# First attention of a four-stage tower: the causal mask written into the score banks by ScalarE instead of added by mask products

## The edit

ScalarE copies a three-block tile (zeros, mask, mask, in bf16) into both banks of an area before the first-pass scores, and the scores are accumulated onto it. The mask products of that pass are gone, except that PE writes the tile by a product for the first two pairs of the first batch. The second pass keeps its mask products; its flags change. GpSimd makes the new tile at the start.

```diff
+        seed_mask = sb("seed_mask", [P, 3, P], BF16)
...
+                pool.memset(seed_mask[:, 0, :], 0.0).then_inc(S["consts"], 1)
...
+                pool.wait_ge(S["consts"], 16)
+                for block in range(1, 3):
+                    pool.tensor_copy(seed_mask[:, block, :], causal[:]).then_inc(S["consts"], 1)
...
+                def seed_area(area_of_pair):
+
+                    act.copy(area_of_pair[:, :, 0:3 * P],
+                             seed_mask[:].rearrange("p (o n) k -> p o (n k)", o=1).to_broadcast([P, 2, 3 * P])
+                             ).then_inc(S["seeded"], 1)
+
                 def iteration(b, u, k):
                     v = 1 - u
+
+                    def seed(p):
+
+                        if stages(b, 0, LAST):
+                            act.wait_ge(S["mx_done"], PAIRS * b + p - 1)
+                            seed_area(area[p % 2])
+
                     if isinstance(b, int) and b == 0:
                         late_copies()
+                    seed(2)
                     if stages(b + 1, 0, LAST):
                         act.wait_ge(S["xT_mm"], b + 2)
                         wait(act, S["v_mm"], b + 1)
                         act.copy(xT.rearrange("p c t -> p (c t)"), misc[1]).then_inc(S["xT_done"], 1)
+                    seed(3)
                     if stages(b - 2, 0, LAST):
                         act.wait_ge(S["xt2_mm"], b - 1)
                         act.copy(x2T.rearrange("p c t -> p (c t)"), misc[0]).then_inc(S["xt2_done"], 1)
+                    seed(4)
+                    seed(5)
+                    seed(6)
                     if stages(b + 1, 0, LAST):
                         act.wait_ge(S["k_mm"], b + 2)
                         wait(act, S["stk_k"], 16 * SLOTS6 * (b + 1))
                         act.copy(qkp[1][:, 0].rearrange("p c t -> p (c t)"), misc[1]).then_inc(S["kh_done"], 1)
+                    seed(7)
...
                             act.activation(probs[:, p], area[p % 2][:, :, 0:3 * P], ACT.Exp).then_inc(S["exp_done"], 1)
+                    if stages(b + 1, 1, LAST):
+                        for i in range(2):
+                            act.wait_ge(S["exp_done"], PAIRS * b + 7 + i)
+                            seed_area(area[i])
...
-                    if p < 2:
-                        wait(pe, S["exp_done"], PAIRS * b - 1 + p)
-                    else:
-                        pe.wait_ge(S["mx_done"], PAIRS * b + p - 1)
+                    wait(pe, S["seeded"], PAIRS * b + p - 1)
                     for i in range(2):
                         hd = 2 * p + i
                         dst = area[p % 2][:, i, :]
+                        if isinstance(b, int) and b == 0 and p < 2:
+                            pe.matmul(dst[:, 0:3 * P], identb[:], seed_mask[:].rearrange("p n k -> p (n k)"), start=True, stop=True)
                         pe.matmul(dst[:, 0:T], stackq[0:ROWS, u, hd, P:T], stackk[0:ROWS, u, hd, :],
-                                  start=True, stop=False)
-                        pe.matmul(dst[:, P:T], identb[:], causal[:], start=False, stop=True)
-                        pe.matmul(dst[:, T:T + P], stackq[0:ROWS, u, hd, 0:P], stackk[0:ROWS, u, hd, 0:P],
-                                  start=True, stop=False)
-                        mm = pe.matmul(dst[:, T:T + P], identb[:], causal[:], start=False, stop=True)
+                                  start=False, stop=True, skip_group_check=True)
+                        mm = pe.matmul(dst[:, T:T + P], stackq[0:ROWS, u, hd, 0:P], stackk[0:ROWS, u, hd, 0:P],
+                                       start=False, stop=True, skip_group_check=True)
                     mm.then_inc(S["sn_mm"], 1)
```

More of the change, by code:

```diff
@@ L325, in tower_kernel @@
             stk_q stk_k sn_mm mxn_done mx_done mneg_done mT_mm mT_done mrow
-            st_mm exp_done pv_mm oa_done ot1_mm rr_done on_done ot2_mm oT_done wo_mm
+            seeded st_mm exp_done pv_mm oa_done ot1_mm rr_done on_done ot2_mm oT_done wo_mm
             hbo_done h1_done stat2 mv2 veps2 rstd2 xn_done xt2_mm xt2_done lg_mm gl_done ge_done g_step hsum_done rk_mm xslot_done
@@ L487, in _ @@
                     spread_row(dst, name, S["w_in"])
-                sp.wait_ge(S["consts"], 15)
+                sp.wait_ge(S["consts"], 18)
                 sp.wait_ge(S["set_done"], 1)
@@ L638, in _ @@
                 pool.iota(cand[:], pattern=[[1, 1]], base=0, channel_multiplier=1).then_inc(S["consts"], 1)
-                pool.wait_ge(S["consts"], 12)
+                pool.memset(seed_mask[:, 0, :], 0.0).then_inc(S["consts"], 1)
+                pool.wait_ge(S["consts"], 13)
                 pool.affine_select(out=before[:], in_=before[:], compare_op=ALU.is_ge, fill=1.0, base=0,
@@ L1019, in candidates @@
                 def candidates():
-                    dve.wait_ge(S["consts"], 15)
+                    dve.wait_ge(S["consts"], 18)
                     dve.tensor_single_scalar(cand_e[:], cand[:], EXPERTS - 1, op=ALU.bitwise_and).then_inc(S["p_const"], 1)
@@ L1823, in shifted_scores @@
                         pe.matmul(dst[:, 0:T], stackk[0:ROWS + 1, u, hd, 0:P], stackq[0:ROWS + 1, u, hd, :],
-                                  start=True, stop=False)
-                        pe.matmul(dst[:, 0:P], causal[:], identb[:], start=False, stop=True)
+                                  start=True, stop=True, skip_group_check=True)
+                        pe.matmul(dst[:, 0:P], causal[:], identb[:], start=False, stop=True, skip_group_check=True)
                         pe.matmul(dst[:, T:T + P], stackk[0:ROWS + 1, u, hd, P:T], stackq[0:ROWS + 1, u, hd, P:T],
-                                  start=True, stop=False)
-                        mm = pe.matmul(dst[:, T:T + P], causal[:], identb[:], start=False, stop=True)
+                                  start=False, stop=True, skip_group_check=True)
+                        mm = pe.matmul(dst[:, T:T + P], causal[:], identb[:], start=False, stop=True, skip_group_check=True)
                     mm.then_inc(S["st_mm"], 1)
@@ L1875, in iteration @@
                         pe.wait_ge(S["wT_done"], WT_STEPS + 3)
-                        pe.wait_ge(S["consts"], 15)
+                        pe.wait_ge(S["consts"], 18)
                         pe.wait_ge(S["ones_done"], 2)
```

## The program it belongs to

```python
x = layernorm(h)                                   # (8, 256, 256)
q, k, v = heads(x @ Wq.T), heads(x @ Wk.T), heads(x @ Wv.T)
attn = (q * 16 ** -0.5) @ k.T                      # (8, 16, 256, 256)
attn = where(causal_mask, -inf, attn)
h = h + merge(softmax(attn) @ v) @ Wo.T + bo
```

## The kernel as it stood

| | |
|---|---|
| time, median of 3 runs | 772.52 us (771.33 to 777.4) |
| the profiled execution | 770.59 us, span 768.8 us |
| mean granted clock of TensorE | 0.974 of full |
| PE busy | 704.0 us (92%) |
| VectorE busy | 443.6 us (58%) |
| ScalarE busy | 358.0 us (47%) |
| GpSimd busy | 129.7 us (17%) |
| first attention, its first-pass scores (L1809) | first start at 34.4 us, last at 219.6 us |

### Profiler output for the unedited kernel

How to read it: one execution, slowest core, us unless ns; L and a number is a source line. 1 busy time by engine, 2 the same in 40 slices (tenths; PEclk the granted TensorE clock), 3 DMA queues, 4 the chain that set the end, 5 groups by cost and what they waited for, 6 DMA issues and landing times.

```text
span 768.8 us, 16222 instructions
## 1 busy us (share of the span) xinstructions
PE 704.0 (92%) x5713; PEld 576.6 (75%) x5713; DVE 443.6 (58%) x1129; ACT 358.0 (47%) x613; POOL 129.7 (17%) x166
## 2 busy tenths in 40 slices
PE   5597999999989999999999999998899999999855
PEld 4466878887768999999999999996566656665433
DVE  3567688888674442354222232232768988877686
ACT  2242464345534121221221222222998999989735
POOL 2010113232132210000000200201462234011100
PEclk9899999999999999999999999999999999999975
DMA  6989266356637566555555655581864467435002
GB/s 167 178 163 272 41 94 103 78 83 91 107 129 274 176 208 228 196 157 192 178 178 192 207 178 192 170 202 45 119 104 74 58 110 109 57 51 61 1 15 96
DMA packets 70839, 102.54 MB, mean 133 GB/s; under 512 B 8416, under 2 KB 58600, under 8 KB 70640
## 3 DMA queue, kind: packets, MB, share of 16 engines
q1 hardware_dynamic: 67376, 93.15, 51.5%
q0 software_dynamic: 3136, 8.40, 4.2%
q10 hardware_dynamic: 256, 0.07, 0.0%
HBM read 63.75 MB, written 12.58 MB: 99 GB/s over the span
## 4 chain that ended last, share of the span: by engine, by line
PE 63%; DVE 16%; ACT 7%; DMA 6%; issue 5%; POOL 1%; ACTq 0%; SPq 0%; DVEq 0%; POOLq 0%
PE psum L2102 18%; PE psum L2153 18%; DVE arena L1345 8%; DMA arena<-arena 5%; PE psum L1782 4%; PE psum L2045 3%; PE psum L1806 2%; PE psum L2060 2%; ACT arena L841 2%; PE psum L2074 1%; PE psum L2051 1%; DVE arena L1198 1%; POOL w0T L703 1%; PE psum L2130 1%; PE psum L2336 1%
## 5 line engine op out<-in xcount | busy, mean ns | idle before, releaser
L2102 PEld LDWEIGHTS psum<-arena 128*128 128x128 f32 x1248 | 144.9, 192 | 2.1 <-issue 0.3
L2102 PE MATMUL psum<-arena 128*128 128x128 f32 x1248 | 146.1, 276 | 0.1
L2153 PE MATMUL psum<-arena 128*128 x624 | 141.3, 380 | 0.8 <-DVE arena L1491 0.8
L870 ACT ACTIVATE arena<-psum,arena 128x128 f32<-128x128 f32 x156 | 44.5, 368 | 194.7 <-PE psum L2102 115.1
L2153 PEld LDWEIGHTS psum<-arena 128*128 128x128 f32 x624 | 115.7, 190 | 15.2 <-issue 1.2
L1473 DVE TENSOR_SCALAR arena<-psum,arena 128x128 f32<-128x128 f32 x156 | 44.0, 344 | 80.9 <-PE psum L2102 68.2
L2060 PE MATMUL psum<-arena 96*128 96x256 bf16 x512 | 74.9, 274 | 9.1 <-ACT arena L840 5.7
L1345 DVE TENSOR_TENSOR arena<-arena 128x1024 f32<-128x1024 f32 x64 | 79.9, 1315 | 4.5 <-ACT arena L840 2.6
L2060 PEld LDWEIGHTS psum<-arena 96*128 96x128 bf16 x512 | 44.3, 97 | 44.0 <-ACT arena L841 14.4
L703 POOL DMA_INDIRECT w0T<-yg,pos x32 | 37.4, 1169 | 222.5 <-DMA yg<-arena 176.2
L1491 DVE TENSOR_TENSOR arena<-psum,arena 128x256 f32<-128x256 f32 x39 | 16.6, 425 | 96.5 <-PE psum L2153 96.5
(11 more groups left out here) (308 smaller groups left out, 1176.8 us busy)
## 6 DMA issues: line engine op xcount, KB each, us to landing
arena<-in_L_ffn_w_dram SPq DMA_DIRECT2D x47, 1024.0 KB, 5.0
arena<-arena SPq DMA_DIRECT2D x192, 128.0 KB, 5.1
arena<-xg SPq DMA_DIRECT2D x39, 128.0 KB, 2.0
yg<-arena SPq DMA_DIRECT2D x39, 128.0 KB, 1.7
out_dram<-arena SPq DMA_DIRECT2D x8, 256.0 KB, 2.1
xg<-zeros SPq DMA_DIRECT2D x9, 128.0 KB, 2.7
arena<-in_x_dram SPq DMA_DIRECT2D x8, 128.0 KB, 3.2
arena<-in_L_ffn_b_dram SPq DMA_DIRECT2D x1, 1024.0 KB
```

The lines of the kernel that those rows point to most:

```text
L870: ins = act.activation(hidT[:, v, c, :], psum[:, 2 * v, c * P:(c + 1) * P], ACT.Relu, bias=b1c[:, v, c:c + 1])
L2102: mm = pe.matmul(psum[:, 2 * v + c // HALF, (c % HALF) * P:(c % HALF + 1) * P], w1b[:, i % W1_BUFS, d, c * P:(c + 1) * P], xtT[:, v, d, :] ...
L2153: mm = pe.matmul(y_bank, hidT[:, u, c, :], w2s[:, one(e), c, :].rearrange("p o n -> p (o n)"), start=(c == 0), stop=(c == HC - 1))
```

## Forecast, written ahead of the run

The prediction took each batch to follow its first pass, slowed by the round of reduction, copy and products and by ScalarE's order: +1.4 us a batch after the PE saving, +11 us over eight batches, 783.5 us, between 776 and 791.

## On the chip

Change in run time: +1.6%.

The changed kernel takes 784.77 us (median of 10 runs, 782.77 to 790.68), the kernel before 772.79 us (10 runs, 768.72 to 777.4). The ratio is 1.0161 with a 95% interval of 1.013 to 1.0193: slower by 12 us, against the 11 us forecast. The profiled execution took 787.94 us, 3 us above the median, with a span of 786.1 us and a mean granted clock of 0.955 (0.974 before); the profiled execution of before lay 2 us under its median. So the two spans lie 17 us apart, 5 us more than the medians. Part of this is not of the change: the second attention, whose code is the same in both, took 190.4 us in the one trace (its first product at 534.8, its last at 725.2 us) and 193.3 us in the other (549.2 to 742.5).

A forecast was written before the change was run, and what follows sets the result against it.

The forecast's parts named there:

- The forecast loop: Each batch is one loop through the first pass of scores: what that pass gains or loses, the batch gains or loses.
- The relief: First pass: 32 mask products a batch removed, 0.06 us each back to back, so 1.8 us of PE a batch.
- nearly all on the chain: Claim that nearly all of the 1.8 us of PE mask products a batch lay on the chain.
- way to the other side: Copies and hand-overs hide in ScalarE's 5.4 us idle; half the PE saving, 0.9 us a batch, shows: 765 us; over 1% faster: 0.07.
- The order: ScalarE runs in order: the last pair's copy stands behind the 0.58 us key copy, which waits for 1.8 us of products.
- One round of a score area: First pass: 0.96 reduction, 0.8 copy, 0.35 products, about 0.45 hand-overs: 2.55 us, 1.3 a pair against 0.96 by VectorE alone.
- laid out at 12.8 us: First pass from 137.2: key products at 144.1, last copy until 147.3, last pair until 147.8, end at 150.0, not 148.65.
- +1.4 us a batch over eight batches: Net loss of each batch after the PE saving, from the later end of the first pass; +11 us in all.

## Review

### Why the prediction was right, and where its terms were off

**The main cause.** In the first pass of scores (the one whose row maxima VectorE takes) the scores of each pair from the third on now wait for a ScalarE copy of 0.81 us that can itself only start when VectorE has reduced the pair two before. With the same waits and order but the copy cut to 16 columns (0.18 us) the kernel took 770.4 us; with the full copy it takes 784.8 us, before the change 772.8 us. The length of that copy in the hand-over from reduction to scores is the whole loss. Two runs say what it is not: the same copies made into a spare tile, with PE waiting for none, took 773.9 us, so it is not ScalarE's load; and the kernel without mask products and without copies took 770.8 us, so it is not that PE became too sparse. Nor is it the clock by itself: at a mean granted clock of 0.965 the kernel with the short copy took 770.0 and 770.5 us, the changed one 782.8 to 784.5 us.

**The forecast loop held.** The forecast laid one pass out: everything after the first pass follows from its end, so the batch gains or loses what the pass does. Over batches four to eight the pass went from 11.15 to 12.73 us in the mean and a batch from 24.89 to 26.60 us, so 1.6 us of loss in the pass came back as 1.7 us a batch. In the four of them that ran wholly at full clock a batch lost 1.50 us, close to the forecast 1.4.

**How near the total came is partly luck.** The time, 784.8 us, stands 1.3 us from the forecast 783.5. But the forecast had eight equal losses and no term for the clock or for transfers, and in the profiled executions the eight batches lost +1.6, +5.7, -2.0, four times about 1.5 and +2.5 us, 13.9 together. Another 2.9 us lay in the second attention, which the change does not touch (190.4 us before, 193.3 after, and 193.3 too in the kernel with the copies made into a spare tile).

**The relief is small.** The forecast set 1.8 us of PE work a batch, nearly all on the chain, against the copies. By itself, with the mask products left out and no copies, the relief brings the pass only 0.5 us (11.37 to 10.84), because VectorE's reductions, 0.955 us each for eight pairs with 1.6 us of other work between them, are next in line. It brings the kernel no measurable time (770.8 us, ratio 0.9987, interval 0.9958 to 1.0016), although the first attention's last maxima came 6.2 us earlier in the trace; why that is lost behind the first attention stays open. The forecast's way to the other side was that copies and hand-overs hide in ScalarE's idle time and half the PE saving shows, for 765 us; with no copy at all the kernel does not get there. The step "nearly all on the chain" was true of the trace before and no measure of what its removal gives.

**The order was named rightly.** The forecast said that the last pair's copy stands behind the key copy, which waits for the key products. With that one copy moved ahead of the key copy the kernel took 777.9 us, 6.9 us less than the changed kernel; a steady batch took 25.31 us (99.18 to 225.72 us over five) instead of 26.60. The remaining 5 us lie in part in the shorter waits of the other pairs (a steady batch 0.42 us over the one before the change) and in part in the first batch, whose pass took 14.02 instead of 11.20 us. The two shares aren't independent: with the tiny copy the order costs little (0.50 us of wait), since what stands in line is short.

**The sizes that were off.**
- One round of a score area (reduction, copy, products, back to the reduction) was put at 2.55 us: 0.96 + 0.8, and 0.8 for products and hand-overs. On one area the reductions start 2.39 us apart (145.15 to 147.54), and the hand-overs around the copy are 0.02 and 0.06 us: the reduction from 145.15 ends after 0.97 us and the copy starts at 146.14; it ends at 146.94 and the product starts at 147.00. From there to the next reduction it is 0.54 us, so products and hand-overs together took 0.62 us.
- The pass of that batch was laid out at 12.8 us and took 13.20. Most of the 0.4 us stands ahead of the key products, which start 7.19 us in where 6.9 was forecast. The first reduction comes 1.37 us after the first product (1.12 before); VectorE was at an earlier batch's expert ranks until 144.65, 0.50 us before it starts.
- "+1.4 us a batch over eight batches" was too smooth. The second batch alone lost 5.7 us (its maxima were copied at 77.72 instead of 70.42 us, the first batch's at 47.34 instead of 45.76), and the third gave 2.0 us back. In these windows of the kernel before (first fence) and of the changed one (second fence), the columns are busy time and count of each engine, granted clock, DMA share and GB/s:

```profile
60.00:75.00 15.00, 13.48 (x106) 11.23 (x104) 12.14 (x22) 4.42 (x8) 0.00 (x0) 1.00 1.01 285
80.00:220.00 140.00, 135.61 (x1504) 111.73 (x1501) 111.64 (x308) 67.06 (x103) 38.22 (x46) 1.00 0.54 97
220.00:245.00 25.00, 21.58 (x225) 17.83 (x226) 11.87 (x55) 10.91 (x20) 6.17 (x7) 0.93 0.48 165
```

```profile
60.00:75.00 15.00, 10.27 (x61) 7.70 (x52) 7.55 (x11) 7.40 (x11) 0.00 (x0) 0.66 0.84 279
80.00:220.00 140.00, 122.06 (x1244) 96.43 (x1243) 108.47 (x299) 95.34 (x143) 33.92 (x43) 1.00 0.50 83
220.00:245.00 25.00, 19.56 (x177) 15.06 (x176) 14.26 (x45) 13.40 (x19) 6.17 (x7) 0.80 0.45 115
```

From 80 to 220 us the granted clock is full (1.00) in both: the loss of 1.5 us in each of the four batches there has nothing to do with the clock. The eighth batch, which lost 2.5 us, ends at 236.79 us, and from 220 to 245 us the clock was 0.80 after the change against 0.93 before.

At 60 to 75 us it was 0.66 against 1.00. PE, waiting for a transfer and for copies, had been busy for 0.68 us from 60 to 62 and 0.83 us from 62 to 64, and from 64 to 72 us the clock was 0.50. The second batch's key products (L1810) ran in it, and one group of transposes (L1917); first their rows, then the key products of the same batch in the kernel before:

```profile
64.63 1.91 PE L1917 MATMUL psum<-ident,arena 128*128 128x128 f32 x8
...
69.68 3.73 PE L1810 MATMUL psum<-arena,w0T 128*128 128x256 f32 x8
```

```profile
64.91 1.94 PE L1782 MATMUL psum<-arena,w0T 128*128 128x256 f32 x8
```

The key products took 1.8 us longer, and the transposes 0.9 us longer than in a batch at full clock (1.04 us): by these rows some 2.7 of the second batch's 5.7 us are the clock's, an estimate. The kernel with the last copy moved kept 1.00 in this window, and its second batch took 25.5 us against 30.4. The 2.0 us given back by the third batch are a transfer: the one behind the second batch's maxima took 6.67 us before and 3.59 us after the change, while the third batch's own pass lost 1.1 us (11.27 to 12.37). In the chains:

```profile
70.81 6.67 DMA arena<-arena
```

```profile
78.11 3.59 DMA arena<-arena
```

The Trainium skill bears on the sums in two places. "Perfetto Trace Analysis", section Tensor Engine Instruction (MATMUL, LD_WEIGHTS), says that ScalarE's queue is strictly first in, first out; by that rule the last pair's copy cannot pass the key copy ahead of it, and the trace agrees: it starts at 153.51, behind the key copy of 153.03, though its reduction was done by 152.13. "PSUM — Partial Sum Buffer", section Specifications (TRN2), gives 0.83 ns per element for a ScalarE copy of 2-byte elements into PSUM. The copies here write 4-byte elements; between 16 columns (0.18 us) and 768 (0.81 us) the traces show 0.84 ns a column, so nearly all of the copy's cost is its width.

The same page of the Trainium skill, section The four PSUM rules, says that a product without `start` adds to what ScalarE wrote only where the bank's written-bits are still set, and that ScalarE doesn't set them. That bears on the changed flags of the second pass, whose last score product no longer has `start=True`; no run here tried the other flags.

### What to carry to other kernels

Moving work from a busy engine to an idle one pays only if the receiver isn't put into a hand-over that the busy engine waits for: add up the round (reduction, copy, products) and compare it with what the slowest engine alone would take, not the busy shares. Before handing work to an engine that runs its list in order, read what stands ahead of it there; one copy behind a wait for other products was over half of this loss (6.9 of 12 us). And before paying for a relief, ask what is next in line: here 1.8 us of PE work taken out freed 0.5 us of the pass.

### What the runs showed that was not expected

- Hand-overs around the copy are nearly free when the next engine stands ready: 0.02 us from reduction to copy and 0.06 us from copy to product. Products and hand-overs together took 0.62 us a round, where 0.8 had been assumed.
- A copy of 16 columns took 0.17 to 0.18 us and kept a three-engine hand-over as fast as two (770.4 against 770.8 us without any copy). An extra wait in the round cost next to nothing here; the length of the copy was what cost.
- 62 further ScalarE copies, 51.7 us of busy time, changed the time by no measurable amount (ratio 1.0014, interval 0.999 to 1.0038) when nobody waited for them.
